# Graph attention on one core: two passes over the edge slots merged into one pass with slots sorted per chunk

## What was changed

The maxima pass, the write of the rows to DRAM and their way back go. Rows are fetched once, into two rings of 16 chunks. Ahead of the fetch the 128 slots of each chunk are sorted by node: TensorE spreads the keys, ScalarE takes signs of the differences, a product with ones counts them into ranks, ScalarE makes a permutation matrix of the ranks, and a product moves the payload; this runs 15 groups of 4 chunks ahead. In each block of 16 chunks the source terms are transposed so that slots lie along the free axis, and one scan on VectorE gives the maximum of each segment; the last slot of each segment is handed to its node by a small product in three bf16 parts. The maximum is a running one: with each block the shift is renewed for all nodes, and the accumulator of the tile that the block goes on with is rescaled. The term of the node itself is added after the last chunk, not before the first. Of the 392 scatters, 80 stand before the row fetches and 312 behind them. The loops of the pass are written out, not hardware loops.

The diff, cut:

```diff
-            sp.wait_ge(tab_ready, 1)
-            sp.dma_start(node_rows(h_table[:, HW:RW]), stab_words.rearrange("p (t k) -> p t k", t=NT)).then_inc(h_out, 16)
...
-            def four_rows(q):
-                return ring[:, G * q:G * q + G, :].rearrange("p u f -> p (u f)")
-            for g in range(T1 // G):
-                for u in range(G * (g % 4), G * (g % 4) + G):
-                    sp.wait_ge(gath_h[u], 16 * (g // 4 + 1))
-                sp.dma_start(fetched[g, :, :], four_rows(g % 4)).then_inc(kept[g % 4], 16)
-            for q in range(4):
-                sp.wait_ge(kept[q], 16 * (T1 // (4 * G)))
-            sp.wait_ge(turned, T1 + 8)
-            for g in range(T1 // G):
-                if g >= 4:
-                    sp.wait_ge(hp_ready, G * g + G)
...
+            for c in range(BEFORE):
+                send(c)
+            pool.wait_ge(h_out, 16)
+            for n in range(T1):
+                b, u = n // BL, n % BL
+                if u == 0:
+                    pool.wait_ge(decoded, b + 1)
+                if b > 1 and u % G == 0:
+                    pool.wait_ge(hp_ready, 4 * G + n - 2 * BL + G)
+                fetch(ring[b % 2][:, u, :], h_table, idx1[:, n:n + 1], gath_h[G * (b % 2) + u // G])
+            for c in range(BEFORE, C0):
                 send(c)
             for d in (0, 1):
@@ -414,49 +419,91 @@
...
-                act.activation(noh[:, u % 4, :], spots[:, :], ACT.Abs, scale=-1.0, bias=lo1[:, ds(n, 1)]).then_inc(noh_ready, 1)
-            for u in range(2):
-                distances(u, u)
-            with act.Fori(0, T1 // 8) as i:
-                for u in range(8):
-                    act.wait_ge(turned, 8 * i + u + 9)
-                    act.wait_ge(v_done, 8 * i + u + 1)
-                    act.activation(asT[0:3 * H, u % 2, :], PS[0:3 * H, 4 + u % 2, 0:P // 2].bitcast(bf16), ACT.Copy).then_inc(ast_ready, 1)
...
+            def signs(h):
+                for u in range(G):
+                    n = G * h + u
+                    act.wait_ge(keyed, G * h + G)
+                    if h:
+                        act.wait_ge(ranked_in, n - G + 1)
+                    act.activation(sg[:, u, :], PS[:, 2, u * P:(u + 1) * P], ACT.Sign, bias=kap[:, n:n + 1]).then_inc(signed, 1)
+            def places(s):
+                if s > 1:
+                    act.wait_ge(ordered, G * (s - 1))
+                if s <= T1 // G:
+                    act.wait_ge(ranked_in, G * s)
+                    got = act.activation(ranks, PS[:, 3, 0:G], ACT.Copy)
+                if s > 1:
+                    if (s - 2) // G > 1:
+                        act.wait_ge(decoded, (s - 2) // G - 1)
+                    got = act.activation(sorted_pay[:, (s - 2) % (2 * G), :], PS[:, 3, G:3 * G], ACT.Copy)
+                got.then_inc(collected, 1)
+                if s <= T1 // G:
+                    act.wait_ge(collected, s)
+                    for u in range(G):
+                        act.activation(apart_[:, u, :], iota2, ACT.Abs, scale=-1.0, bias=ranks[:, u:u + 1]).then_inc(apart_done, 1)
+                    act.wait_ge(apart_done, G * s)
+                    act.activation(sorting, apart_, ACT.Relu, scale=-1.0, bias=onesf[:, 0:1]).then_inc(sorting_ready, 1)
+            def source_terms(b):
+                for q in range(G):
+                    act.wait_ge(gath_h[G * (b % 2) + q], 64 * (b // 2 + 1))
+                if b:
+                    act.wait_ge(spread_out, b)
+                act.activation(scol.rearrange("p (u h) -> p u h", u=BL), ring[b % 2][:, :, D:HW], ACT.Copy).then_inc(scol_ready, 1)
+            def turned_onehots(g):
+                act.wait_ge(oht_ps, g + 1)
+                if g:
+                    act.wait_ge(adc_done, G * g)
+                act.activation(ohT, PS[:, 0, 0:256].bitcast(bf16).rearrange("p (u e) -> p u e", u=G), ACT.Copy).then_inc(oht_ready, 1)
+            def wide_onehots(g):
+                act.wait_ge(oh_ready, G * g + G)
+                if g > 1:
+                    act.wait_ge(agg_done, G * (g - 1))
+                own = slice(G * (g % (2 * G)), G * (g % (2 * G)) + G)
+                act.activation(oh[:, G * (g % 2):G * (g % 2) + G, :], ohb[:, own, :], ACT.Copy).then_inc(oh_wide, 1)
+            def exps(g):
+                act.wait_ge(z_ready, g + 1)
+                if g > 1:
+                    act.wait_ge(agg_done, G * (g - 1))
+                act.activation(scaled[:, G * (g % 2):G * (g % 2) + G, D:HW], small[:, 2, :].rearrange("p (u h) -> p u h", u=G), ACT.Exp).then_inc(p_ready, 1)
+            act.wait_ge(keys_kept, NG)
+            for h in range(LEAD):
+                signs(h)
+                if h:
+                    places(h)
+            source_terms(0)
+            turned_onehots(0)
+            wide_onehots(0)
+            turned_onehots(1)
+            exps(0)
+            for g in range(T1 // G):
+                b, q = g // G, g % G
+                if q == 3 and b + 1 < NB:
+                    act.wait_ge(fz_ready, b + 1)
+                    act.activation(fac[:, 1, :], fac[:, 0, :], ACT.Exp).then_inc(fac_ready, 1)
+                if g + LEAD < T1 // G:
+                    signs(g + LEAD)
+                if g + 2 < T1 // G:
+                    turned_onehots(g + 2)
+                if g + 1 < T1 // G:
+                    wide_onehots(g + 1)
+                    exps(g + 1)
+                if g + LEAD < T1 // G + 2:
+                    places(g + LEAD)
+                if q == 0 and b + 1 < NB:
+                    source_terms(b + 1)
             act.wait_ge(shift_ready, 1)
             act.activation(n1[:, :, :], n0[:, :, :], ACT.Exp).then_inc(self_exp, 1)
...
-            def values(i, u):
-                pe.wait_ge(noh_ready, 4 * G * i + u + 1)
-                pe.wait_ge(max_taken, 4 * G * i + u + 1)
-                for b in range(2):
-                    mm(PS[:, (u % 2) * 2 + b, :], noh[:, u % 4, :], nbig[:, :, :].rearrange("p a b -> p (a b)"), start=True, stop=False)
-                pe.wait_ge(ast_ready, 4 * G * i + u + 1)
-                for h in range(H):
-                    last = mm(PS[:, (u % 2) * 2 + h // 4, (h % 4) * P:(h % 4 + 1) * P], sel[:, h, :], asT[:, u % 2, :],
-                              start=False, stop=h % 4 == 3)
-                last.then_inc(v_done, 1)
...
+            def keys(h):
+                for u in range(G):
+                    n = G * h + u
+                    if h:
+                        pe.wait_ge(signed, G * h)
+                    mm(PS[:, 2, u * P:(u + 1) * P], selm[0:LR + 1, n % LR:n % LR + 1].broadcast_to([LR + 1, P]), loT[0:LR + 1, n // LR, :],
+                       start=True, stop=True).then_inc(keyed, 1)
+            def counts(h):
+                for u in range(G):
+                    n = G * h + u
+                    pe.wait_ge(signed, n + 1)
+                    if h:
+                        pe.wait_ge(collected, h)
+                    mm(PS[:, 3, u:u + 1], sg[:, u, :], one16[:, 0:1], start=True, stop=True).then_inc(ranked_in, 1)
+            def ordering(h):
+                pe.wait_ge(sorting_ready, h + 1)
+                pe.wait_ge(collected, h + 1)
+                for u in range(G):
+                    n = G * h + u
+                    to = G + 2 * u
+                    mm(PS[:, 3, to:to + 2], sorting[:, u, :], pay[:, n, :], start=True, stop=True).then_inc(ordered, 1)
+            def spread_block(b):
+                pe.wait_ge(scol_ready, b + 1)
+                pe.wait_ge(decoded, b + 1)
+                if b:
+                    pe.wait_ge(merged, b)
+                pe.transpose(PS[:, 4, 0:128], scol, identf[:, :])
+                mm(PS[:, 4, 256:256 + BL], below, L16[:, b % 2, :], start=True, stop=True)
+                mm(PS[:, 4, 128:256], levels[:, b % 2, :, :].rearrange("p u h -> p (u h)"), steps, start=True, stop=True).then_inc(spread_out, 1)
+            def turn_best(b):
+                pe.wait_ge(scanned, b + 1)
+                pe.transpose(PS[:, 4, 0:128], zz, identf[:, :]).then_inc(zt_done, 1)
+            def best_of_nodes(b):
+                pe.wait_ge(best_ready, b + 1)
+                pe.wait_ge(oh_ready, BL * b + BL)
+                for u in range(BL):
+                    last = mm(PS[:, 4, 25 * u:25 * u + 25], ohb[:, (BL * b + u) % (2 * BL), :], best[:, u, 0:25], start=True, stop=True)
+                last.then_inc(best_out, 1)
...
+            def to_edges(g):
+                tiles = loads(pe, mybir.EngineType.PE, tile_of[0][0:1, G * g:G * g + G], NT - 1)
                 pe.wait_ge(oht_ready, g + 1)
+                pe.wait_ge(shifted, g // G + 1)
+                if g:
+                    pe.wait_ge(z_ready, g)
                 for u in range(G):
-                    mm(PS[:, 2 + q % 2, u * 2 * H:(u + 1) * 2 * H], ohT[:, u, :], ADC[:, ds(tiles[u], 1), :].rearrange("p a k -> p (a k)"),
+                    to = u * 2 * H
```

(282 more changed lines are left out.)

272 lines of the change are left out of this document (100 added, 172 removed).

## The computation

```python
h = (x @ W).reshape(n, HEADS, OUT_DIM)                      # 8 heads of 32
a_src = jnp.einsum('nhc,hc->nh', h, att_src)
a_dst = jnp.einsum('nhc,hc->nh', h, att_dst)
e = jax.nn.leaky_relu(a_src[src] + a_dst[dst], NEG_SLOPE)
m = jax.ops.segment_max(e, dst, num_segments=n)
e = jnp.exp(e - m[dst])
denom = jax.ops.segment_sum(e, dst, num_segments=n)
alpha = e / (denom[dst] + 1e-16)
out = jax.ops.segment_sum(h[src] * alpha[:, :, None], dst, num_segments=n)
...
x = _layernorm(x + _L0_gnn_ref(...))
# layer 1: proj = einsum('ni,rio->rno', x, W); m = proj[etypes, src]; segment_sum by dst, and the same backward
x = _layernorm(x + _L1_gnn_ref(...))
```

## Where the time went without the edit

| | before |
|---|---|
| time, median of 3 | 2858.61 us (2858.19 to 2859.31) |
| time of the profiled execution | 2857.43 us |
| span of its trace | 2855.6 us |
| granted TensorE clock, mean | 0.911 |
| TensorE (PE) busy | 2457.7 us, 86% |
| VectorE (DVE) busy | 1906.8 us, 67% |
| GpSimd (POOL) busy | 1597.2 us, 56% |
| ScalarE (ACT) busy | 822.1 us, 29% |
| moved by DMA | 411.48 MB |

### Profiler output for the unedited kernel

How to read it: one execution, slowest core, us unless ns; L and a number is a source line. 1 busy time by engine, 2 the same in 40 slices (tenths; PEclk the granted TensorE clock), 3 DMA queues, 4 the chain that set the end, 5 groups by cost and what they waited for, 6 DMA issues and landing times.

```text
span 2855.6 us, 50132 instructions
## 1 busy us (share of the span) xinstructions
PE 2457.7 (86%) x11184; PEld 1338.9 (47%) x11185; DVE 1906.8 (67%) x5572; ACT 822.1 (29%) x2227; POOL 1597.2 (56%) x1664
## 2 busy tenths in 40 slices
PE   5899799888887999996799999999999786778871
PEld 2433355555554555563344445555555443434330
DVE  6599799999998999997810003445454555555557
ACT  0399544444443333332233332222222100000000
POOL 2000377777677777777400006777777677777770
PEclk7899999999998999998899999999999778776675
DMA  1100477666665444444243335666666633333333
GB/s 60 50 0 0 158 226 227 214 209 208 210 210 118 143 143 143 144 143 130 90 151 147 149 149 181 207 205 202 204 203 204 146 102 105 105 105 105 104 103 61
DMA packets 182485, 411.48 MB, mean 144 GB/s; under 512 B 45842, under 2 KB 64644, under 8 KB 182404
## 3 DMA queue, kind: packets, MB, share of 16 engines
q1 hardware_dynamic: 109956, 242.35, 24.3%
q0 software_dynamic: 72448, 168.14, 23.7%
HBM read 239.56 MB, written 170.79 MB: 144 GB/s over the span
## 4 chain that ended last, share of the span: by engine, by line
PE 47%; issue 18%; DVE 14%; POOL 8%; DVEq 6%; DMA 5%; ACT 2%; ACTq 1%; POOLq 0%
PE PS L506 46%; POOL WR L362 7%; DMA WR<-y_table,rows_of 5%; DVEq L243 3%; DVE M L923 2%; DVE arena L915 2%; DVE X L742 1%; DVE arena L739 1%; DVE WR L1009 1%; DVE WR L739 1%; ACT arena L415 1%; DVEq L923 1%; DVE n L1043 1%; ACT arena L414 1%; PE PS L630 1%
## 5 line engine op out<-in xcount | busy, mean ns | idle before, releaser
L506 PE MATMUL PS<-WR,arena 128*128 128x512 f32 (+2 forms) x3216 | 1181.0, 493 | 50.1 <-ACT ACC L477 18.4
L362 POOL DMA_INDIRECT WR<-y_table,rows_of x832 | 790.0, 950 | 609.4 <-DMA y_table<-ACC 331.9
L506 PEld LDWEIGHTS PS<-WR,arena 128*128 128x128 f32 (+1 forms) x3216 | 494.3, 169 | 567.5 <-issue 300.1
L506 PE MATMUL PS<-WR 128*128 128x257 f32 (+2 forms) x1724 | 622.8, 474 | 146.8 <-DMA WR<-y_table,rows_of 98.6
L1100 DVE TENSOR_TENSOR ACC<-ACC,PS 128x257 f32 x816 | 345.9, 424 | 455.5 <-PE PS L506 437.6
L362 POOL DMA_INDIRECT WR<-h_table,idx x416 | 393.5, 946 | 456.8 <-DVEq L910 303.7
L506 PEld LDWEIGHTS PS<-WR 128*128 128x128 f32 (+2 forms) x1724 | 343.7, 220 | 473.8 <-DMA WR<-y_table,rows_of 322.1
L506 PE MATMUL PS<-arena 128*128 128x128 bf16 (+2 forms) x4260 | 470.7, 257 | 57.6 <-DVE arena L915 41.5
L915 DVE TENSOR_REDUCE arena<-PS 128x8 f32<-128x1024 f32 x416 | 505.8, 1220 | 11.8 <-PE PS L506 11.8
L366 POOL DMA_INDIRECT order_table<-load,spot x392 | 397.0, 1013 | 127.9 <-issue 127.9
L506 PEld LDWEIGHTS PS<-arena 128*128 128x128 bf16 (+1 forms) x4260 | 301.3, 101 | 209.5 <-issue 49.3
(11 more groups left out here) (167 smaller groups left out, 1497.5 us busy)
## 6 DMA issues: line engine op xcount, KB each, us to landing
fetched<-WR SPq DMA_DIRECT2D x104, 552.0 KB
WR<-fetched SPq DMA_DIRECT2D x104, 552.0 KB
y_table<-ACC SPq DMA_DIRECT2D x200, 256.0 KB, 2.0
y_table<-WR SPq DMA_DIRECT2D x200, 256.0 KB, 2.8
WR<-y_table,rows_of POOLq DMA_INDIRECT x832, 3.1
WR<-h_table,idx POOLq DMA_INDIRECT x416, 2.9
order_table<-load,spot POOLq DMA_INDIRECT x392
WR<-L_gnn_Wf SPq DMA_DIRECT2D x2, 2048.0 KB, 13.3
```

The lines of the kernel that those rows point to most:

```text
L362: pool.indirect_dma_start(out=to, out_offset=None, in_=table, in_offset=bass.IndirectOffsetOnAxis(ap=column, axis=0)).then_inc(done, 16)
L506: return pe.matmul(*args, **kw)
```

## On the chip

The kernel now needs 1.1% less time.

The changed kernel takes 2825.45 us (median of 4 runs, 2822.85 to 2826.58). Its ratio to the kernel before is 0.9885, 95% interval 0.9868 to 0.9902: 1.15% faster, 33 us. The profiled execution took 2825.43 us, its span is 2822.6 us.

The account below looks back on a forecast made before the run. Maxima and attention passes in succession were taken to bound the path, 997 us. Pass 770, prologue 90, self terms 21 and transitions 10 gave 890, minus 107, perhaps more with better overlap: 2735 us, range 2600 to 2870.

Parts of the forecast that it names:

- A time that stays the same: Whole kernel: outcome in which the change leaves the time the same; chance 0.02, against faster 0.8 and slower 0.18.
- The work of VectorE a chunk: Merged pass: 0.95 us today plus 0.16 for the running maximum and 0.5 for small operations, about 1.6 us.
- ScalarE was put at 1.35: Merged pass: 0.34 us a chunk today plus a sign and a distance, 0.38 us each, and copies, about 1.35 us.
- TensorE at 1.25: Merged pass: 0.94 us a chunk today plus four small products of at most 0.08 us, about 1.25 us.
- The prologue: Ahead of the merged pass: sorting of 15 groups and the first block, some 90 us.
- the end: Behind the merged pass: self terms, 21 us, plus some 10 us for transitions.
- The 312 scatters behind the fetches: After the attention fetches: 1.32 us each, 413 us, just fitting before the row fetches of the next stage.
- 1.85 us a chunk: Merged pass: three engines handing over will not reach the largest engine's work, so 1.85 us a chunk, 770 us in all.
- handovers that serialize to 2.3 us a chunk: Merged pass, slower case: 957 us plus 120, then about 2940 us for the kernel; slower had chance 0.18.
- a better overlap: Prologue, merged pass and end: perhaps more gain than the 107 us of the sum where the overlap is better.

## Review

### Why the prediction was wrong

The forecast was 2735 us, 2600 to 2870. The time went the way it said and lies inside its range, but the gain was 33 us and not 124. A time that stays the same, within 2%, had been given a chance of 0.02, and the measured change is 1.15%.

The main cause of the measured outcome: the maxima pass of some 570 us went, and almost all of it was paid back by the pass that stayed. That pass grew from 415 to 879 us, and 68 us of prologue came ahead of it. Of the 464 us that the pass grew by, 227 are work of VectorE (394 to 621 us busy) and 237 are VectorE standing idle (21 to 258 us). The work was foreseen. The idle time is the term that was mis-sized.

Step by step:

- The work of VectorE a chunk was put at 1.6 us and is 1.49. Right. ScalarE was put at 1.35 and is 1.03, TensorE at 1.25 and is 1.53. The sum counted its work at the pace of before; in the pass it ran at a granted clock of 0.68 where it had 0.98, and a product of 264 columns took 607 ns on average where it had taken 423.
- The prologue was put at 90 us and is 68; the end at 31 us with the transitions and is 22. Both on the safe side.
- The 312 scatters behind the fetches were said to just fit ahead of the next stage. They fit: GpSimd then waited another 65 us for the tables.
- **The step that failed: the pass was given 1.85 us a chunk, that is 0.25 us on top of the fullest engine for handing over. It took 2.11 us, 0.62 over VectorE's work.** No row stood behind the 0.25. The prediction did name the danger, handovers that serialize to 2.3 us a chunk; the measured pass lies midway between that and its own figure. Over 416 chunks the 0.26 us are 109 us, more than the whole miss of 90; the shorter prologue and end gave some 30 of it back, and the forecast had taken 16 us off its sum of 890 us in the hope of a better overlap.

What the 0.62 us consist of was not visible in the amount of anybody's work, only in the order of it. Per block of 16 chunks (34.6 us, 24.5 of them work of VectorE):

- 3.1 us stand ahead of the first add of the four groups. VectorE's queue loads six tile numbers into registers there in 0.97 us, at a place where its work has just run out; before the change the load took 0.34 us and lay under four one-hots.
- 2.3 us are gaps between the small steps of the maxima and the shift, 1.7 of them ahead of the updates of the running maximum, which go by fours, with a register load ahead of each four.
- 3.2 us fall in the second group, 1.5 ahead of the scan and 1.7 ahead of an add that waits for TensorE's sum. ScalarE did 2.3 us of sorting for a group far ahead before it copied the source terms that TensorE and VectorE needed at once.

Two runs show that most of these are on the path. With only the order of ScalarE changed, so that it copies the source terms first, the kernel took 2785.4 us, 40 us less, with the same work on every engine: the 1.5 us ahead of the scan went, and of the 1.7 us ahead of the add 1.3 stayed. With the register loads moved a group ahead as well, it took 2740.5 us, 85 us less in all. So 85 us, of a miss of 90, are waits that the order of instructions made. That this lands near the forecast is in part luck: even then the pass took 797 us, 1.92 us a chunk and not 1.85, and the shorter prologue and end make up for that.

Two explanations that the profile suggests did not hold as they first look. TensorE idles 6 us in each block while VectorE renews the shift, and behind that eight of its products take 1.9 us where they took 1.1. It looks like the cause. But with 30 idle products put into that stretch, the clock granted in the pass rose from 0.68 to 0.78, the eight products took 1.0 us again, and the kernel took 2819.3 us, not resolved from 2825.5; with useful work moved into the stretch it took 2831.7 us. The page "TensorE: Matmul & The Clock Gate" of the Trainium skill, section "HAM oscillation — how this bites in real kernels", advises, for a matmul with few rows that waits between its bursts, to arrange the loop so that TensorE stays at work and keeps its rate. The clock did follow that here; the time did not, since the filler raised the clock in the third and fourth group of a block (0.69 to 0.88, 0.60 to 0.81), where VectorE hardly waits for TensorE. In the second group, where it waits 1.7 us ahead of an add, the clock stayed (0.74 to 0.71). How much of that wait, 43 us over 25 blocks at most, is the low clock stays open. And ScalarE's added work is not the cause by its amount: with the sorting left out (one run, whose maxima are not those of the nodes), its work in a window of 740 us of the pass fell from 388 to 139 us, and the pass was only 44 us shorter, nearly what the mere change of order gave it (39 us).

A warning for reading a sum of this kind: the parts do not add. With the register loads ahead of the groups shortened alone (0.97 to 0.34 us), 2.3 us a block of idle time went ahead of the first adds, some 56 us in all, and the kernel took 2806.6 us, only 19 less; the rest came back further down, 0.5 us a block ahead of the scan and 0.8 ahead of later adds. In the kernel with both changes of order VectorE still idles 6.9 us of 31.3 in a block, most of it for TensorE. What that is made of was not tried; a clock nearer to 1.00 may count there.

### What to carry to other kernels

When two passes are merged into one with three engines handing over, sum each engine's work, and then look for what stands in the wrong place of each queue: an item that another engine waits for, placed behind work for later, costs most of its delay once a period, however idle the engine is on the average (here 1.7 us of a block for a delay of 2.3). Loads of addresses into registers belong well ahead of the instruction that uses them, under long instructions; at the start of a group they are seen as idle time put down to issue. An idle TensorE with a halved clock beside it is a symptom to be tested with filler products, not yet a cause; and the test reaches only the groups in which the clock really rises.

### What the runs showed of the hardware

- A load of six tile numbers, starting two before the group, takes VectorE's queue 0.97 us, and one of four aligned numbers 0.34 us: neither the number nor the alignment alone was varied. In the maxima pass before, loads of four that began one place before a multiple of four took 0.96 us or more as well, so the place is the likelier reason. The page "DMA: Bandwidth & Descriptors" of the Trainium skill, section "Latency and other measured facts", puts the floor of a tensor load at about 600 ns; the loads here of 0.32 to 0.36 us lie below that, and the measurement decides.
- TensorE stood idle from 786.5 to 792.7 us. Its granted clock, full (1.00) at the start of that stretch, fell to half (0.50) at 788.6 us and was still at half when TensorE went on with its work, up to 816 us. 30 products of 416 columns in each of the 25 idle stretches brought the mean in the window of the pass from 0.68 to 0.78 and not to 1.00.
